# A graph network's edge kernel: TensorE looks up 1 and 2 of 8 columns in turn instead of 2 and 3 (2 in the first pass)

## The edit

TensorE looks up one column in even chunks and two in odd ones, in the layers (before: two and three) and in the first pass (before: two). GpSimd gathers the other 7 and 6. The one-hots of a pair of chunks are 384 instead of 640 (first pass: 512) wide, and those of the layers fit in one region. The table of source numbers for the lookups has 202 instead of 303 rows, which takes two transposes instead of three. The gathers of the nodes' last sums, and the scatter of the destination scores, have 128 instead of 125 rows; the three more rows read a row of zeros and write rows that nobody reads.

```diff
--- before.py
+++ after.py
@@ -38,17 +38,16 @@
 LAST = E - (P - 1) * T
 
 ON_ACT = 4
-KPE = (2, 3)
+KPE = (1, 2)
 KMAX = max(KPE)
 WIDE = sum(KPE) * P
 PE_COLS = CH * KMAX
+NT = -(-PE_COLS // P)
 PIECES = 4
 NJ = 25
-NJA = 20
-HOT = 2 * NJA * WIDE // 2
+HOT = 2 * NJ * WIDE // 2
 PAIRS = (5 * CH + 1) // 2
 LH = 1
-K1 = 2
 T0 = T // 2
 NQ = N // NJ
 GJ = 5
@@ -118,7 +117,7 @@
         rows2 = dram("rows2", (EP + 1, WG))
         rowsg = dram("rowsg", (EP + 1, F))
         ed_nodes = dram("ed_nodes", (N, H))
-        ed_edges = dram("ed_edges", (EP + N, H))
+        ed_edges = dram("ed_edges", (EP + P * NJ, H))
 
 
 
@@ -135,6 +134,7 @@
         es_w = sb("es_w", [P, T, H])
         arena = sb("arena", [P, NJ * WG + 4 * K * WG])
         union = arena[:, 0:NJ * WG]
+        agg2_all = union.rearrange("p (j w) -> p j w", w=WG)
         agg2 = union[0:NQ, :].rearrange("q (j w) -> q j w", w=WG)
         crossq = union[0:NQ, 0:NJ * P].rearrange("q (j p) -> q j p", p=P)
         crossq2 = union[0:NQ, NJ * P:2 * NJ * P].rearrange("q (j p) -> q j p", p=P)
@@ -142,12 +142,12 @@
         sm_b = union[:, T * H:2 * T * H].rearrange("p (t h) -> p t h", h=H)
         reached = union[:, 2 * T * H:2 * T * H + H * P].rearrange("p (h n) -> p h n", h=H)
         zeros = union[:, 0:T * H // 2]
-        hot_a = arena[0:NQ, 0:HOT].bitcast(BF16).rearrange("q (b j n) -> q b j n", b=2, j=NJA)
+        hot = arena[0:NQ, 0:HOT].bitcast(BF16).rearrange("q (b j n) -> q b j n", b=2, j=NJ)
         node_id = sb("node_id", [NQ, NJ])
         src_row = dst_f[0:NQ, 0:WIDE].bitcast(F16).rearrange("q (b n) -> q b n", b=2)
         dst16 = union[:, T * H:T * H + T // 2 + 1].bitcast(F16)[:, 0:T + 1]
         src_cols = sb("src_cols", [P, PE_COLS])
-        src_T = sb("src_T", [P, 3, P], F16)
+        src_T = sb("src_T", [P, NT, P], F16)
         diag4 = sb("diag4", [P, H, P])
         flat4 = diag4[0:96, :, :].rearrange("p h n -> p (h n)")
         be_rows = flat4[:, 0:L * F].rearrange("p (l f) -> p l f", l=L)
@@ -167,7 +167,8 @@
         by_lane = sb("by_lane", [P, 2 * K * F])
         mask_x = sb("mask_x", [P, 2, F, K])
         x_nodes = sb("x_nodes", [NQ, 2 * NJ * F])
-        agg = sb("agg", [NQ, NJ, F])
+        agg_all = sb("agg", [P, NJ, F])
+        agg = agg_all[0:NQ, :, :]
         cen = sb("cen", [NQ, 2, GJ, F])
         stage = arena[:, NJ * WG:]
         msg2 = stage[:, 0:2 * K * WG].rearrange("p (b k w) -> p b k w", b=2, k=K)
@@ -189,14 +190,13 @@
         attr2_c = by_lane[:, 4 * P:8 * P].rearrange("p (b d) -> p b d", b=2)
         parts1 = x_nodes[:, 0:NJ * 3 * W1R // 2].bitcast(BF16).rearrange("q (j a w) -> q j a w", j=NJ, a=3)
         left1 = cen[:, :, :, :].rearrange("q b k f -> q (b k f)")[:, 0:GJ * W1R].rearrange("q (k w) -> q k w", w=W1R)
-        wide1 = 2 * K1 * P // 2
-        src_row1 = dst_f[0:NQ, 0:2 * wide1].bitcast(F16).rearrange("q (b n) -> q b n", b=2)
+        half1 = WIDE // 2
         hot1 = []
         for tile, lo, hi in ((arena[0:NQ, :], 0, T * H), (arena[0:NQ, :], T * H + T, NJ * (WG + W1R)),
                              (agg[:, :, :].rearrange("q j f -> q (j f)"), 0, NJ * F),
                              (cross_flat[0:NQ, :], 8 * P, NJ * NQ), (x_nodes, NJ * 3 * W1R // 2, 2 * NJ * F)):
             lo = -(-lo // 8) * 8
-            hot1 += [tile[:, at:at + wide1].bitcast(BF16) for at in range(lo, hi - wide1 + 1, wide1)]
+            hot1 += [tile[:, at:at + half1].bitcast(BF16) for at in range(lo, hi - half1 + 1, half1)]
         assert len(hot1) >= 2 * NJ
         used = [HOT - NJ * WG]
 
@@ -234,12 +234,10 @@
         above = sb("above", [P, P])
         ones = sb("ones", [P, P])
         xin = sb("xin", [NQ, NJ, F])
-        hot_b = (xin[:, :, :].rearrange("q j f -> q (j f)"),
-                 es_w[0:NQ, :, :].rearrange("p t h -> p (t h)")[:, L * CW:])
-        hot_b = [v[:, 0:(NJ - NJA) * WIDE // 2].bitcast(BF16).rearrange("q (j n) -> q j n", n=WIDE) for v in hot_b]
         x1 = x_nodes[:, 0:NJ * F].rearrange("q (j f) -> q j f", f=F)
         xg = x_nodes[:, NJ * F:].rearrange("q (j f) -> q j f", f=F)
-        ed_sb = sb("ed_sb", [NQ, NJ, H])
+        ed_all = sb("ed_sb", [P, NJ, H])
+        ed_sb = ed_all[0:NQ, :, :]
         ed0 = sb("ed0", [P, H])
         sq = sb("sq", [NQ, GJ, F])
         st_sum = sb("st_sum", [NQ, 2, GJ])
@@ -249,8 +247,8 @@
         node = sb("node", [NQ, 8, NJ])
         deg, incl, last, first = (node[:, i, :] for i in range(4))
         nonempty, cmean, tmpn, lastc = (node[:, i, :] for i in range(4, 8))
-        last_i = sb("last_i", [NQ, NJ], I32)
-        slot_i = sb("slot_i", [NQ, NJ], I32)
+        last_i = sb("last_i", [P, NJ], I32)
+        slot_i = sb("slot_i", [P, NJ], I32)
         diag = sb("diag", [P, 2, P])
         pen_m = sb("pen_m", [P, 2, P])
         carry = sb("carry", [P, 2, H])
@@ -325,7 +323,7 @@
         found_ps, hot_done, parts_ready, node_id_set = (sem(n) for n in (
             "found_ps", "hot_done", "parts_ready", "node_id_set"))
         cg_ready, cg_used = sem("cg_ready"), sem("cg_used")
-        eps_set = sem("eps_set")
+        eps_set, ed_set = sem("eps_set"), sem("ed_set")
         be_steps = sem("be_steps")
         out_ready, out_done = sem("out_ready"), sem("out_done")
 
@@ -340,11 +338,6 @@
         def node_rows(table):
             return table.rearrange("(q j) w -> q j w", j=NJ)
 
-        def hot_at(pair, j):
-
-            b = pair % 2
-            return hot_a[:, b, j, :] if j < NJA else hot_b[b][:, j - NJA, :]
-
         def found(n):
 
             b = n % 2
@@ -352,7 +345,7 @@
 
         def found1(c):
 
-            return psum[:, 3 + 3 * (c % 2), 0:K1 * 3 * W1R].rearrange("p (m n) -> p m n", n=3 * W1R)
+            return psum[:, 3 + 3 * (c % 2), 0:KPE[c % 2] * 3 * W1R].rearrange("p (m n) -> p m n", n=3 * W1R)
 
         def halves(g):
 
@@ -411,7 +404,7 @@
             for g in range(NG):
                 if g == NG - 1:
                     sp.wait_ge(src_T_sb, 1)
-                    for i in range(3):
+                    for i in range(NT):
                         rows = min(P, PE_COLS - i * P)
                         sp.dma_start(pe_src[i * P:i * P + rows, :], src_T[0:rows, i, :]).then_inc(pe_src_out, 16)
                 sp.wait_ge(es_sb, 2 * g + 2)
@@ -485,11 +478,11 @@
                     sp.wait_ge(hot1_done, pair - 1)
                 for d in range(2):
                     at = (2 * pair + d) % CH * KMAX
-                    of = pe_src[at + KMAX - K1:at + KMAX, :].rearrange("m e -> (m e)")
-                    sp.dma_start(src_row1[:, pair % 2, d * K1 * P:(d + 1) * K1 * P], of.partition_broadcast(NQ))\
+                    of = pe_src[at + KMAX - KPE[d]:at + KMAX, :].rearrange("m e -> (m e)")
+                    sp.dma_start(src_row[:, pair % 2, d * KPE[0] * P:(d * KPE[0] + KPE[d]) * P], of.partition_broadcast(NQ))\
                         .then_inc(src1_in[pair % 2], 16)
 
-            sp.wait_ge(pe_src_out, 48)
+            sp.wait_ge(pe_src_out, 16 * NT)
             sp.wait_ge(bc_used, 2)
             load_cols1(0)
             load_cols1(1)
@@ -597,6 +590,7 @@
                 pool.sem_inc(passed[0], 1)
 
             pool.memset(eps_f[:, :], F * F * EPS).then_inc(eps_set, 1)
+            pool.memset(ed_all[:, :, :], 0.0).then_inc(ed_set, 1)
             pool.memset(src_i[:, :], 0).then_inc(pads_set, 1)
             pool.memset(dst_i[:, :], 4095).then_inc(pads_set, 1)
             pool.memset(next_i[:, :], 4096).then_inc(pads_set, 1)
@@ -635,6 +629,8 @@
             pool.memset(cat_s[:, :], 0.0).then_inc(consts_set, 1)
             pool.memset(be_rows[:, :, :], 0.0).then_inc(consts_set, 1)
             pool.memset(ones16[:, :], 1.0).then_inc(consts_set, 1)
+            pool.memset(last_i[:, :], EP).then_inc(consts_set, 1)
+            pool.iota(slot_i[:, :], [[1, NJ]], base=EP, channel_multiplier=NJ).then_inc(consts_set, 1)
             def gather_chunk(c, s, table, ring, ready, cols):
                 for k in range(cols):
                     pool.indirect_dma_start(ring[:, s, k, :], None, table,
@@ -657,20 +653,20 @@
                     pool.wait_ge(hop_steps, (c - SL + 1) * K)
                     pool.wait_ge(es_done, c - SL + 1)
                     settle()
-                gather_chunk(c, c % SL, table1, gather1, g1_ready, K - K1)
+                gather_chunk(c, c % SL, table1, gather1, g1_ready, K - KPE[c % 2])
             for s in range(SL):
                 pool.wait_ge(rows1_out[s], 16 * uses(s))
             pool.wait_ge(last_ready, 1)
             pool.wait_ge(ed_zeroed, 96)
             settle()
-            gather_nodes(rows1, agg, agg_in)
+            gather_nodes(rows1, agg_all, agg_in)
 
             pool.wait_ge(slots_ready, 1)
             pool.wait_ge(ed_out, 16)
             settle()
             for j in range(NJ):
                 pool.indirect_dma_start(ed_edges, bass.IndirectOffsetOnAxis(ap=slot_i[:, j:j + 1], axis=0),
```

(37 more changed lines are left out.)

## The computation

```python
# N=3125 nodes, E=103125 edges sorted by dst (incl. self loops), F=64, ED=32, H=4 heads, L=5 layers
edge_index = jnp.stack([src, dst])
h = jnp.maximum(_layernorm(x), 0.0)
x = x + _L0_gnn_ref(h, edge_index, ...)
h = jnp.maximum(_layernorm(x), 0.0)
x = x + _L1_gnn_ref(h, edge_index, edge_attr_32, ...)

def _L0_gnn_ref(...):
    # attention: scores from h[src], h[dst]; softmax over the edges of a dst; weighted sum of h[src]
    h = jnp.einsum('ni,hio->nho', x, W_att)
    e = jnp.einsum('eho,ho->eh', h[src], a_src) + jnp.einsum('eho,ho->eh', h[dst], a_dst)
    alpha = _segment_softmax(leaky_relu(e, 0.2), dst, N)
    local = segment_sum(alpha[:, :, None] * h[src], dst).mean(axis=1)
    # two hops of the mean over neighbours
    for _ in range(2):
        g = segment_sum(g[src], dst) / deg
    return concatenate([local, g @ W_g + b_g]) @ W_w + b_w

def _L1_gnn_ref(...):
    for l in range(5):
        h = _leaky(x @ W1[l] + b1[l]) @ W2[l] + b2[l]
        e = _leaky(edge_attr @ We1[l] + be1[l]) @ We2[l] + be2[l]
        msg = h[src] * e * dot_scale[l]
        agg = segment_sum(msg, dst, num_segments=n)
        x = layernorm(x + agg * res_w[l]) * ln_g[l] + ln_b[l]
    return x
```

## The kernel as it stood

| of the kernel before | |
|---|---|
| median of 3 runs | 8590.94 us |
| the profiled execution's own time | 8603.78 us |
| its span | 8602.0 us |
| TensorE matmul busy | 5864.5 us (68%), 45052 instructions |
| TensorE weight load busy | 4923.4 us (57%) |
| VectorE busy | 5255.8 us (61%) |
| ScalarE busy | 1742.5 us (20%) |
| GpSimd busy | 4586.9 us (53%) |
| mean granted TensorE clock | 0.769 of full |
| chain that ended last | PE 50%, issue 23%, DVE 13% |

### One profiled run, no edit

One profiled execution on the slowest core, in us unless ns is written; L12 is line 12 of the kernel. 1 busy time (PEld: TensorE's weight loads), 2 busy tenths in 40 slices (PEclk: granted clock), 3 DMA queues, 4 the chain that ended last, 5 costly groups with the idle time before them and its releaser, 6 DMA issues.

```text
span 8602.0 us, 121138 instructions
## 1 busy us (share of the span) xinstructions
PE 5864.5 (68%) x45052; PEld 4923.4 (57%) x45052; DVE 5255.8 (61%) x13496; ACT 1742.5 (20%) x3762; POOL 4586.9 (53%) x4427
## 2 busy tenths in 40 slices
PE   5666763444446777776777777777777777677775
PEld 4555542333334666665666666666666666566665
DVE  5555565666665666665665656666656666566665
ACT  1000113555553111111111111111111111111111
POOL 4444557666663555554555545555555555455554
PEclk8777776666677788886887767888878888688787
DMA  2222324777673222222222222222222222122222
GB/s 76 79 79 79 82 76 147 244 242 241 236 242 127 68 74 76 72 74 54 74 76 70 74 55 68 76 77 76 75 55 74 74 81 74 52 74 74 72 72 59
DMA packets 518553, 827.70 MB, mean 96 GB/s; under 512 B 121146, under 2 KB 227328, under 8 KB 504912
## 3 DMA queue, kind: packets, MB, share of 16 engines
q1 hardware_dynamic: 372592, 645.06, 22.5%
q0 software_dynamic: 145376, 174.90, 10.3%
HBM read 384.89 MB, written 434.48 MB: 95 GB/s over the span
## 4 chain that ended last, share of the span: by engine, by line
PE 50%; issue 23%; DVE 13%; another core or an unknown queue 5%; ACT 3%; POOL 3%; DMA 2%; SPq 1%; DVEq 0%; ACTq 0%; POOLq 0%
PE psum L1175 36%; PE psum L1192 6%; DVE arena L1512 2%; PE psum L1019 2%; POOL agg L647 2%; DVE arena L1314 2%; DVE arena L1577 2%; PE psum L1187 2%; PE psum L1006 2%; ACT arena L804 1%; DVE arena L1323 1%; DVE run L1302 1%; DMA by_lane<-attr_last 1%; DVE by_lane L1638 1%
## 5 line engine op out<-in xcount | busy, mean ns | idle before, releaser
L640 POOL DMA_INDIRECT gring<-tableh,src_i x2778 | 2881.7, 1037 | 2667.2 <-DVE gring L1621 1663.1
L1175 PE MATMUL psum<-penalty,arena 125*128 125x192 bf16 x25240 | 2878.5, 266 | 900.9 <-issue 873.3
L1175 PEld LDWEIGHTS psum<-penalty,arena 125*128 125x128 bf16 x25240 | 2341.2, 105 | 1261.2 <-issue 1215.8
L640 POOL DMA_INDIRECT gring<-table,src_i x1414 | 1440.1, 1018 | 1068.3 <-issue 418.7
L1577 DVE TENSOR_SCALAR arena<-dst_f,node_id 125x640 bf16<-125x640 f16 x5060 | 1688.6, 387 | 0.0
L1615 DVE TENSOR_REDUCE gring<-psum 128x128 f32<-128x384 f32 x505 | 329.9, 653 | 2009.3 <-PE psum L1175 1379.5
L872 ACT COPY run<-by_lane 128x512 f32<-128x512 f32 x505 | 570.1, 1129 | 4692.3 <-DVE by_lane L1638 3794.5
L1192 PEld LDWEIGHTS psum<-arena 128*128 128x128 f32 x4040 | 677.5, 234 | 125.6 <-issue 102.0
L1192 PE MATMUL psum<-arena 128*128 128x128 f32 x4040 | 692.8, 320 | 61.3 <-issue 58.8
L1006 PE MATMUL psum<-by_lane,mask_x 128*128 128x256 f32 x1616 | 574.2, 525 | 205.2 <-DVE arena L1314 133.7
L1019 PE MATMUL psum<-x_nodes,arena 125*128 125x204 bf16 x3450 | 468.7, 284 | 268.1 <-issue 241.1
(11 more groups left out here) (243 smaller groups left out, 4752.3 us busy)
## 6 DMA issues: line engine op xcount, KB each, us to landing
rows<-arena SPq DMA_DIRECT2D x101, 1296.0 KB
acts<-arena SPq DMA_DIRECT2D x505, 256.0 KB
arena<-acts SPq DMA_DIRECT2D x505, 256.0 KB
rowsg<-run SPq DMA_DIRECT2D x505, 256.0 KB
gring<-tableh,src_i POOLq DMA_INDIRECT x2778
rows<-run SPq DMA_DIRECT2D x101, 256.0 KB
dst_f<-pe_src SPq DMA_DIRECT2D x253, 93.8 KB
gring<-table,src_i POOLq DMA_INDIRECT x1414
```

The lines of the kernel that those rows point to most:

```text
L640: pool.indirect_dma_start(ring[:, s, k, :], None, table, bass.IndirectOffsetOnAxis(ap=src_i[:, c * K + k:c * K + k + 1], axis=0))\
L1175: ins = mm(found(n)[:, m, :], hot_at(n // 2, j)[:, at:at + P], parts[:, j, :, :].rearrange("q a f -> q (a f)"), start=(j == 0), stop=(j == ...
```

## Forecast, written ahead of the run

GpSimd's gathers were to become the bound in the layers; savings of 780 us there, 240 us in the first pass and 20 us in the node gathers sum to 1040 us, giving 7550 us (7300 to 7900).

## Measured

The edit hardly moved the run time (+0.33%).

The changed kernel takes 8618.51 us (median of 37 runs, 8582.51 to 8668.32) where the kernel before takes 8597.43 us in the same series: a ratio of 1.0033, 95% interval 1.0019 to 1.0048. TensorE has 31% fewer matmuls, and the time is a third of a per cent longer.

A forecast was written before the change was run, and what follows sets the result against it.

The forecast's parts named there:

- TensorE is what ends last, and GpSimd has slack: Layers: TensorE ends last; GpSimd, waiting 1598.8 us for VectorE to free the gather ring, has slack to take over work.
- 2.4 us and a share of the issue gaps go: Layers: dropping 25 of 62.5 weight-load and matmul pairs saves TensorE 2.4 us a chunk and part of its issue gaps.
- TensorE needs about 7 us with gaps: Layers: after the change TensorE needs about 7 us a chunk, gaps included, less than GpSimd's 8.7 us.
- GpSimd becomes the bound, 8.7 to 9.1 us a chunk: Layers: GpSimd's 6.5 gathers bound a chunk at 8.7 to 9.1 us instead of 10.4, taking 780 us off.
- VectorE's share: Layers: one-hots 384 instead of 640 wide save VectorE 1.5 to 2 us a chunk, its sum some 0.2 us.
- The first pass: First pass: 9.3 us a chunk instead of 11.8, over 101 chunks, some 240 us less.
- The node gathers: Gathers of the nodes, with 128 rows: 20 us less at most.
- The rival that was named: Layers: back-to-back gathers slow each other to over 1.65 us; at 1.75 us, time near 9050 us; chance of slower 0.06.

## Afterwards

### Why the prediction was wrong

**The outcome and its main cause.** Forecast were 7550 us (7300 to 7900), measured 8618.51 us, no gain at all. The main cause is that GpSimd's indirect gathers hold TensorE back: in a long run of them it starts its instructions in steps of about 0.7 us, and the signals that its lookups are done reach VectorE late. So gathers and lookups are not independent, and a gather more costs TensorE time. With the changed kernel's fetches made as plain copies of the same size from the sync queue the kernel took 6551.52 us where the kernel before took 8300.36; the 1980 pauses of about 0.7 us in TensorE's issue became 26, and the delay of its signal where VectorE waited fell from 7.15 us (median) to 0.28. (Not all of that gain is the holding back: 6.5 gathers take GpSimd itself 8.8 us a chunk, and with the copies a chunk takes 6.7.) The change takes 25 matmuls from each chunk and adds one gather, and the two cancel. Run apart, on the chip with 8300.36 us: with the smaller lookups but without the extra gather the kernel took 7779.07; with the extra gather alone it took 9220.51. The two do not add up: by these times a gather costs 1.82 us a chunk beside the large lookups and 1.09 us beside the small ones (taking the changed kernel at 8328 us there, an estimate).

**"TensorE is what ends last, and GpSimd has slack"** was half right. VectorE's sums did wait for TensorE (1333.5 + 582.1 us before, 515.2 + 1800.3 after, from 3000 to 8500 us; the second term is what the profile calls "remote"), and GpSimd did stand idle for 1598.8 us before. After the change most of that wait is no longer for matmuls: over the layers VectorE idled for 2506 us before its sums, and for 1806 of them the lookup's last matmul had already started (before, 576 of 1998). And GpSimd's idle time was no slack: after a pause of the gathers TensorE started 10 to 11 matmuls per us for 6 us before the change, and 0.6 to 3 once the gathers had gone on for 8 us. One more gather in it cost 920 us, 1.82 us a chunk, more than the 1.35 us that GpSimd itself spends on one.

**"2.4 us and a share of the issue gaps go", so that "TensorE needs about 7 us with gaps"**, is the step that failed. TensorE's busy time did fall, from 8.1 to 6.7 us a chunk in the stretch from 5500 to 6000 us. The gaps were taken as a toll on each instruction that falls with their number, and as nothing to do with GpSimd. They grew: before the lookups' matmuls, between 3000 and 8500 us, from 1123.7 to 1456.2 us, while these matmuls fell by 40%; in the stretch TensorE's idle time went from 2.4 to 4.1 us a chunk, and the chunk took 10.7 us instead of the 7 that TensorE was to need. The gaps were known only as "issue", which names no cause; the timeline would have shown that they come in stretches of several us, in steps of 0.71 us, and only late in a run of gathers.

**"GpSimd becomes the bound, 8.7 to 9.1 us a chunk"** did not happen: a chunk took 10.7 us, and GpSimd still waited for VectorE for 906 us. Its own price was right: 1049 ns busy and 0.3 us of issue a gather. With TensorE's lookups nearly out of the way (one matmul in place of 25) a chunk came nearest to that bound, at 9.5 us. What the forecast lacked in the layers is thus about 10.7 - 8.8 = 1.9 us a chunk, an estimate from the chunk's time and GpSimd's own 6.5 x 1.35 us.

**VectorE's share**, 1.5 to 2 us a chunk from the narrower one-hots, was sized too high: a one-hot of 384 columns took 321 ns, not in proportion to 640 columns at 387, so 12.5 of them save 0.8 us a chunk. It decided nothing.

**The first pass** was to give 240 us. Its node gathers begin at 1217.4 us instead of 1261.5, 44 us earlier, for the same reason: 173 gathers instead of 152 in 300 us are 26.6 chunks at 6.5, against 25.3 at 6.

**The node gathers** with 128 rows instead of 125 are shorter, as the rows say (ns min/median/max, first and last start in us; before, then after):

```profile
L647 POOL DMA_INDIRECT agg<-rowsg,last_i x125: 1189/1202/1523, 3896.3 to 8582.9; - x125
L647 POOL DMA_INDIRECT agg<-rows,last_i x25: 1193/1408/3778, 1261.5 to 1308.5; - x25
```

```profile
L643 POOL DMA_INDIRECT agg<-rowsg,last_i x125: 942/947/1699, 3877.2 to 8555.8; - x125
L643 POOL DMA_INDIRECT agg<-rows,last_i x25: 943/1422/4284, 1217.4 to 1264.0; - x25
```

125 times 255 ns are 32 us of GpSimd's time, more than the 20 us allowed. From the first to the last of these starts, over four layers with their chunks, it is 4686.6 us before and 4678.6 after: the layers did not get shorter by more than that.

**The rival that was named**, gathers that slow each other to over 1.65 us, pointed at the right engine and the wrong victim: a gather kept its length, and TensorE lost its rate.

**What stays open.** By what path the gathers reach TensorE was not found, nor whether it is that GpSimd issues them, that they are indirect, or that their addresses are scattered. Three facts bear on it. TensorE runs at 7 to 11 matmuls per us for 7 to 10 us before it falls to about 2 per us. With only 10 matmuls a chunk, and more gathers in the same time, it does not fall into steps, but its signals are 18.1 us late (median, where VectorE waits). And between a lookup's last matmul and the sum that waits for its late signal (over 2 us) TensorE starts at most 62 to 69 more instructions, counted between 3000 and 8500 us in the five traces with gathers and full lookups. That reads like a limit of some 64 instructions whose ends have not been signalled yet, which leave slowly while GpSimd gathers; a slow supply of instructions would not explain late signals. Neither is shown. A wait that held each chunk's gathers back until TensorE was two chunks behind at most won 5% (ratio 0.9502); in its trace 962 us of VectorE's idle time are late signals instead of 1806, and why is not shown. The clock fell with the work (0.769 to 0.691 of full), in stretches in which TensorE had hardly issued anything (0.50 in 11 us with 11 matmuls); that adds to the loss, by how much was not separated.

### What to carry to other kernels

Two engines that wait for each other in the profile are not for that reason independent resources: before work is moved to an engine with idle time, run the kernel once with that work added and nothing taken away. If the time rises, as here by 11%, the idle time was not free. Idle time put down to "issue" is a question, not a constant; look at a timeline of it, beside what the other engines do at that moment. The same holds for "remote": look in the program for what the instruction waits for, and compare the start of the instruction that sets the signal with the end of the wait.

### What the runs showed of the hardware

- Beside a long run of indirect gathers TensorE issues in steps of about 0.71 us, some 2 matmuls per us instead of 7 to 11. Plain copies of the same size from the sync queue do not do this (26 such steps against 1980), nor do GpSimd memsets (7).
- Beside the gathers the signal of a finished lookup reaches VectorE late: where VectorE waits, its sum starts 7.15 us (median) after the start of the last matmul, at most 26 us; with plain copies from the sync queue 0.28 us.
- An indirect gather of 125 rows takes GpSimd 1202 ns, one of 128 rows 947 ns (medians).
- GpSimd memsets of 977 ns side by side with VectorE's one-hots double these, from 311 to 612 ns (one run each, on two chips).
- The kernel before takes 8300 us on one chip and 8697 on another, 4.8% apart: absolute times of different chips say little here.
